# Two heads at a time: separate turned maxima and shifts for the first four heads of a graph network's attention, with new instruction orders

## The chip, the cores and the metric

The kernel runs on one Trainium2 chip, on all 8 of its cores, one program per core with its own two of the sixteen graphs. The metric is the device time in microseconds of the slowest core. Engines: TensorE (PE) multiplies matrices into PSUM, VectorE (DVE), ScalarE (ACT) and GpSimd (POOL) work on tiles of 128 partitions, SyncE (SP) issues transfers.

## What is computed

x is (16, 512, 128), adj (16, 512, 512) with ones at a rate of 1 in 256. Four layers follow each other, each with a residual and a normalisation:

```python
x = _layernorm(x + _L0_gnn_ref(x, adj, ...))   # transformer block, 8 heads, masked by the graph
x = _layernorm(x + _L1_gnn_ref(x, adj, W, a))  # graph attention, one head
x = _layernorm(x + _L2_gnn_ref(x, ..., adj, ...))  # relations 1..4 of adj
x = _layernorm(x + _L3_gnn_ref(x, ..., adj, adj))  # two graph convolutions with elu
```

The change touches the attention of the first layer:

```python
allowed = (adj > 0) | (jnp.swapaxes(adj, 1, 2) > 0) | eye
scores = jnp.einsum('bhqd,bhkd->bhqk', q * scale, k)
scores = jnp.where(allowed[:, None], scores, -jnp.inf)
attn = jax.nn.softmax(scores, axis=-1)
ctx = jnp.einsum('bhqk,bhkd->bhqd', attn, v)
```

## The kernel before

A core works on two graphs, written @0 and @1. Each engine runs a list that is written out by hand (PE_PROGRAM L75, ACT_PROGRAM L105, DVE_PROGRAM L130, POOL_PROGRAM L166, SP_PROGRAM L171); a piece is named role.what.number@graph, the engine takes the pieces strictly in this order, and semaphores hold it where its data isn't ready.

The attention of one graph has 8 heads and 4 tiles of 128 nodes, so 32 score tiles of 128x512. It goes in two passes over the scores.

- **S** (PE L631 to L642, two tiles a piece): scores by query, a 64-row matmul each. VectorE (L1119 to L1132) adds the mask `barred` and takes each row's maximum into `maxima`, one instruction a tile. In the list of VectorE S.n is one tile, in that of PE two.
- **M** (PE L643 to L649, ACT L922 to L927): the maxima of four heads are turned and copied, negated, into `shift`. M.0 needs the sixteen tiles of heads 0 to 3, M.1 those of heads 4 to 7.
- **T** (PE L650 to L674, two heads of one key tile a piece): scores by key, with the shift added by a second matmul (rows of `hot`), and for some slots the mask added by a third. A slot is one key tile of four heads. ScalarE (L928 to L934) takes the exponential of each tile into `probs`, four buffers of one slot each.
- **mask** (POOL L1396 to L1401): for the slots in MASKED (L59) GpSimd multiplies each tile of a slot by `allowed` (built by VectorE, L1104), head by head.
- **V** (PE L675 to L692): a slot's four tiles times the values into C_bank; V.0 to V.3 are heads 0 to 3, then ScalarE copies the bank (**C**, L935 to L940).

S, M and T tiles share a ring of five PSUM banks in the order of PE's list (L469 to L500): a use waits until the use five before it has been read. The banks outside of it hold the projections (**proj**, PE L580 to L595: q, k and v of graph 1 are made during graph 0's attention), the spread of q and k to 64 rows a head (**spread**) and the later layers. VectorE also builds graph 0's mask tile by tile (bmax, blt, bdiag), graph 1's in one go (**barred**, L1090 to L1103), the relation masks (**rel_mask**, L1245 to L1254) and the edge mask of the graph attention (**no_edge**, L1070 to L1077). **mid** pieces are the rest of the first layer and the graph attention, **late** pieces the last two layers; graph 0's run beside graph 1's attention, and graph 1's beside graph 0's late pieces. **mid.x** (POOL L1402 to L1413) adds biases to x for the residual of L1172 to L1180. SP (L531 to L545) loads in list order: xT of graph 1 waits for the first code tile, the late weights for graph 1's codes; x has no wait. GpSimd loads graph 1's codes when xT of graph 1 is there (L1346).

Of the kernel before, what the change touches and what calls it, by code (L numbers as in the profile page):

```python
# [56 lines left out]


# [10 lines left out]
def order(text):  # L69
# [16 lines left out]
    mid.ff2.2@0 mid.ff2.3@0 attn.T.7@1 attn.V.1@1 attn.T.8@1 attn.T.9@1 attn.V.2@1 attn.T.10@1 mid.turn_y1.0@0
    mid.turn_y1.1@0 attn.T.11@1 mid.gat_right.0@0 attn.T.12@1 attn.T.13@1 mid.gat_right.1@0 attn.V.3@1 attn.T.14@1
    attn.T.15@1 mid.gat_h.0@0 mid.gat_h.1@0 attn.V.4@1 attn.V.5@1 attn.V.6@1 attn.V.7@1 mid.gat_turn.0@0
    mid.gat_turn.1@0 mid.gat_sum.0@0 mid.gat_sum.1@0 mid.gat_turn.2@0 mid.turn_ctx.1@1 mid.turn_ctx.0@1
    mid.gat_turn.3@0 mid.gat_sum.2@0 mid.turn_back.0@1 mid.gat_sum.3@0 mid.wo.0@1 mid.turn_back.1@1 late.agg.0@0  # L90
    mid.wo.1@1 late.agg.1@0 mid.turn_z.0@1 late.aggb.0@0 mid.ff1.0@1 late.aggb.1@0 mid.ff1.1@1 mid.turn_z.1@1
    mid.ff2.0@1 mid.ff2.1@1 mid.ff1.2@1 mid.ff1.3@1 late.agg.2@0 mid.ff2.2@1 mid.ff2.3@1 late.agg.3@0 late.aggb.2@0
    late.aggb.3@0 late.rel.0@0 late.rel.1@0 late.rel.2@0 late.rel.3@0 mid.turn_y1.0@1 mid.turn_y1.1@1
    mid.gat_right.1@1 late.turn_y3.0@0 mid.gat_right.0@1 late.turn_y3.1@0 late.near1.0@0 late.root.0@0 mid.gat_h.0@1
    mid.gat_h.1@1 late.near1b.0@0 late.near1b.1@0 late.near1.1@0 mid.gat_turn.0@1 mid.gat_turn.1@1 late.near_w.1@0
    late.near_w.0@0 mid.gat_sum.0@1 mid.gat_turn.2@1 mid.gat_sum.1@1 late.turn_h1.1@0 late.turn_h1.0@0 late.near2.0@0
    late.near2b.0@0 late.near2.1@0 late.near2.2@0 late.near2b.1@0 mid.gat_turn.3@1 late.near2b.2@0 late.near2.3@0
    mid.gat_sum.2@1 mid.gat_sum.3@1 late.near2b.3@0 late.root.1@0 late.near_w.3@0 late.near_w.2@0 late.agg.0@1
    late.agg.1@1 late.agg.2@1 late.aggb.0@1 late.aggb.1@1 late.rel.0@1 late.agg.3@1 late.rel.1@1 late.aggb.2@1
    late.aggb.3@1 late.rel.2@1 late.rel.3@1 late.turn_y3.0@1 late.turn_y3.1@1 late.near1b.0@1 late.near1.0@1  # L100
# [5 lines left out]
    next.proj.2@0 next.proj.0@1 attn.M.0@0 next.proj.1@1 attn.T.0@0 attn.T.1@0 attn.T.2@0 next.spread.0@1 attn.T.3@0  # L106
    next.spread.1@1 attn.T.4@0 attn.T.5@0 next.spread.2@1 attn.T.6@0 attn.T.7@0 attn.T.8@0 attn.T.9@0 attn.T.10@0
    attn.T.11@0 next.spread.3@1 attn.T.12@0 attn.T.13@0 attn.T.14@0 attn.M.1@0 attn.T.15@0 next.proj.2@1 attn.T.16@0
    attn.T.17@0 attn.T.18@0 attn.T.19@0 prep.fold.0@0 attn.T.20@0 attn.T.21@0 attn.C.0@0 attn.T.22@0 attn.T.23@0
    attn.T.24@0 attn.T.25@0 attn.T.26@0 attn.T.27@0 attn.T.28@0 attn.T.29@0 attn.T.30@0 attn.T.31@0 attn.M.0@1  # L110
# [1384 lines left out]
```

## Time and profile before

| | |
|---|---|
| median of 3 runs | 189.66 us (188.78 to 193.86) |
| profiled execution | 191.04 us |
| its slowest core (core 1), first to last instruction | 189.2 us |
| spans of the cores | 185.6 to 189.2 us |
| busy: PE, DVE, ACT, POOL | 165.6, 146.6, 113.5, 77.2 us |

The profile is one execution, shown for its slowest core. Times in the rows are microseconds from the span's start. In a timeline row stand start, duration, engine, source line, operation, output<-inputs, shapes, count and, in brackets, the idle time before it with what ended it. PE is the matmul part of TensorE, PEld its weight loads; the end of a matmul is modelled, and consecutive matmuls overlap.

### The profile page before, as it was taken

The page shows a single profiled execution, that of the slowest core. Times are in us where ns is not written, and L with a number is a line of the kernel's source. Part 1 is how long each engine was busy: PE and PEld are TensorE (multiplying, and loading weights), DVE is VectorE, ACT ScalarE, POOL GpSimd, SP SyncE. Part 2 cuts the span into 40 slices and gives each one's busy share as a digit, 9 for nine tenths or more (in the row PEclk, how much of TensorE's full clock was granted, in tenths as well). Part 3 has the DMA queues.
Part 4 walks back from the last instruction along what each step waited for, and adds up shares of the span by engine and source line. Part 5 has one row for each costly group of instructions (what it writes and reads, how often), then busy time and mean ns, then how long its engine had stood idle before and what let it go on. Part 6 is the DMA issues. An engine that isn't in the chain of part 4 may idle for free.

```text
span 189.2 us, 3088 instructions; the slowest of 8 cores (185.6 to 189.2 us)
## 1 busy us (share of the span) xinstructions
PE 165.6 (88%) x988; PEld 101.0 (53%) x988; DVE 146.6 (77%) x457; ACT 113.5 (60%) x265; POOL 77.2 (41%) x90
## 2 busy tenths in 40 slices
...
DMA packets 2464, 5.99 MB, mean 32 GB/s; under 512 B 400, under 2 KB 912, under 8 KB 2192
## 3 DMA queue, kind: packets, MB, share of 16 engines
...
q1 hardware_dynamic: 1584, 3.43, 5.3%
...
## 4 chain that ended last, share of the span: by engine, by line
PE 61%; DVE 20%; issue 8%; ACT 5%; POOL 4%; DVEq 0%; ACTq 0%; POOLq 0%
PE C_bank L688 6%; POOL probs L1400 4%; DVE stats L1141 4%; PE A_pair L563 3%; DVE state L1157 3%; PE ring_pair L569 3%; PE ring_pair L640 2%; PE ring_pair L663 2%; PE C_bank L813 2%; DVE moments L1146 2%; PE A_pair L730 2%; PE ring_pair L739 2%; PE B_bank L663 2%; PE B_bank L813 2%; PE A_pair L585 2%
## 5 line engine op out<-in xcount | busy, mean ns | idle before, releaser
L1400 POOL TENSOR_TENSOR probs<-probs,allowed 128x512 f32<-128x512 f32 x40 | 45.4, 1166 | 25.8 <-ACT probs L933 24.6
L1130 DVE CUSTOM_DVE_ANT_0 ring_pair<-ring_pair,barred 128x512 f32<-128x512 f32 x26 | 18.5, 710 | 3.0 <-PE B_bank L640 1.2
L933 ACT ACTIVATE probs<-ring_pair 128x512 f32<-128x512 f32 x27 | 16.3, 602 | 6.3 <-PE ring_pair L673 4.6
L1130 DVE CUSTOM_DVE_ANT_0 B_bank<-B_bank,barred 128x512 f32<-128x512 f32 x24 | 16.6, 716 | 3.6 <-PE ring_pair L640 2.0
L933 ACT ACTIVATE probs<-B_bank 128x512 f32<-128x512 f32 x25 | 14.4, 596 | 5.7 <-PE B_bank L673 3.0
L688 PE MATMUL C_bank<-probs,values 128*32 128x512 f32 x128 | 16.4, 602 | 0.4 <-POOL probs L1400 0.4
L1430 POOL TENSOR_TENSOR skip<-state,rows 128x512 f32<-128x512 f32 x2 | 3.0, 1494 | 32.5 <-DVE state L1157 32.5
L640 PE MATMUL ring_pair<-k_pack,q_pack 64*128 64x512 f32 x26 | 12.9, 501 | 2.8 <-DVE maxima L1130 1.9
L1027 ACT ACTIVATE log_var<-moments,eps_tile 128x2 f32<-128x2 f32 x24 | 7.1, 295 | 13.0 <-DVE moments L1146 12.9
L1157 DVE TENSOR_SCALAR state<-state,moments,rstd 128x128 f32<-128x128 f32 x40 | 13.6, 383 | 1.6 <-ACT rstd L1030 0.8
L663 PE MATMUL ring_pair<-q_pack,k_pack 64*128 64x512 f32 x27 | 13.3, 494 | 0.4 <-DVE maxima L1130 0.2
L1141 DVE BATCH_NORM_STATS2 stats<-state 128x6 f32<-128x128 f32 x48 | 11.4, 281 | 0.5
L667 PE MATMUL ring_pair<-shift,hot 64*128 64x512 f32 x27 | 11.4, 421 | 0.0
L1130 DVE CUSTOM_DVE_ANT_0 ring_one<-ring_one,barred 128x512 f32<-128x512 f32 x14 | 10.0, 715 | 0.4 <-PE ring_pair L640 0.4
L663 PE MATMUL B_bank<-q_pack,k_pack 64*128 64x512 f32 x25 | 9.9, 491 | 0.2 <-ACT shift L926 0.2
L640 PE MATMUL B_bank<-k_pack,q_pack 64*128 64x512 f32 x24 | 9.7, 497 | 0.4 <-DVE maxima L1130 0.4
L640 PEld LDWEIGHTS ring_pair<-k_pack,q_pack 64*128 64x128 f32 x26 | 5.1, 195 | 8.1 <-DVE maxima L1130 5.2
L1130 DVE DVE_READ_ACCUMULATOR2_ANT maxima<- 128x1 f32 x64 | 9.0, 141 | 0.0
L1426 POOL CAST q_pack<-codes 128x2048 fp32r<-128x2048 bf16 x2 | 4.2, 2090 | 10.4 <-DVE codes L1261 10.4
L933 ACT ACTIVATE probs<-ring_one 128x512 f32<-128x512 f32 x12 | 7.3, 607 | 1.9 <-PE ring_one L673 1.7
L667 PE MATMUL B_bank<-shift,hot 64*128 64x512 f32 x25 | 8.3, 409 | 0.0
L663 PEld LDWEIGHTS ring_pair<-q_pack,k_pack 64*128 64x128 f32 x27 | 5.3, 196 | 5.5 <-issue 2.1
...
## 6 DMA issues: line engine op xcount, KB each, us to landing
...
```

The costliest lines, as they stand in the source:

```text
L563: last = nc.tensor.matmul(nat(dst)[:, t, :], srcT[:, t * P:(t + 1) * P], wt, start=True, stop=True)
L640: nc.tensor.matmul(bank_of(g, "S", i), pair_of(q_packs, g, h)[:, t * P:(t + 1) * P], pair_of(k_packs, g, h), start=True, stop=True, tile_p ...
L663: nc.tensor.matmul(bank, pair_of(k_packs, g, h)[:, kt * P:(kt + 1) * P], pair_of(q_packs, g, h), start=True, stop=False, tile_position=pla ...
L667: last = nc.tensor.matmul(bank, hot[at, half, :], shift[g][grp][at, :], start=False, stop=on_pool, tile_position=place_of(h))
L688: last = nc.tensor.matmul(C_bank[j * SLOT:(j + 1) * SLOT, :], values[g][:, kt, grp * GROUP + j, :], probs[n % 4][:, j, :], start=(kt == 0) ...
L813: last = nc.tensor.matmul(nat(Y)[:, t, :], agg_T[g][n][:, t * P:(t + 1) * P], w("rel", (RELATION[n] - 1) * P, RELATION[n] * P), start=(n = ...
L933: nc.scalar.activation(probs[slot % 4][:, j, :], bank_of(g, "T", n), ACT.Exp, scale=SCALE).then_inc(exped, 1)
L1027: nc.scalar.activation(third(log_var[g][:, ts(h)]), moments[g][:, ts(h), 1:2], ACT.Ln, bias=eps_tile[:, :]).then_inc(log_ready[role], 1)
L1130: nc.vector.tensor_tensor_reduce(out=bank, in0=bank, in1=barred[g][:, t, :], scale=1.0, scalar=-3e38, op0=ALU.add, op1=ALU.max, accum_out= ...
L1141: last = nc.vector.bn_stats(stats[g][:, t, :], state[g][:, t, :])
L1157: last = nc.vector.tensor_scalar(rows_t, rows_t, moments[g][:, t, 0:1], rstd[g][:, t:t + 1], ALU.subtract, ALU.mult)
L1400: nc.gpsimd.tensor_tensor(probs[n % 4][:, j, :], probs[n % 4][:, j, :], allowed[:, n % TILES, :], ALU.mult).then_inc(masked, 1)
```

## The change

For graph 0 the first four heads become two units of two heads, each with its own turned maxima and shift; heads 4 to 7 stay one unit, and so do both fours of graph 1. S tiles go unit by unit. The T pieces of graph 0's first four heads go pair by pair over the key tiles: all four key tiles of heads 0 and 1, then of heads 2 and 3; their exponentials follow that order, the masks and V keep theirs and wait for the exponential that they need. One M more runs on PE and ACT, one memset more on POOL. All five lists are redone; the start of PE's and POOL's and SP's are shown, the other places are named below. On VectorE rel_mask.0@0 moves from after S.17@1 to before S.16@0, rel_mask.1@0 from before S.31@1 into barred@1, no_edge.0@0 from before S.31@1 to after S.16@1, and allowed@1 from after S.19@1 to after S.17@1. On PE M.1@1 moves ahead of ff2.1@0, on ACT C.1@1 from after gat_exp.2@0 to after gat_exp.0@0, and on PE turn_ctx.1@1 and turn_ctx.0@1 from after gat_turn.2@0 to after gat_turn.0@0. From late.agg.0@1 on the lists differ in a few neighbours.

```diff
+UNITS = (((0, 1), (2, 3), (4, 5, 6, 7)), ((0, 1, 2, 3), (4, 5, 6, 7)))
+UNIT_AT = (0, len(UNITS[0]))
+SCORES = [[(h, t) for unit in UNITS[g] for t in range(TILES) for h in unit] for g in range(GRAPHS)]
+SCORES_OF = [[TILES * sum(len(unit) for unit in UNITS[g][:u + 1]) for u in range(len(UNITS[g]))] for g in range(GRAPHS)]
+UNIT_OF = [{h: (u, k) for u, unit in enumerate(UNITS[g]) for k, h in enumerate(unit)} for g in range(GRAPHS)]
+PROBS = [[(kt, grp * GROUP + 2 * half + e) for grp in range(GROUPS)
+          for kt, half in ([(kt, half) for half in range(2) for kt in range(TILES)] if g == 0 and grp == 0 else
+                           [(kt, half) for kt in range(TILES) for half in range(2)])
+          for e in range(2)] for g in range(GRAPHS)]
+PROB_AT = [{at: i for i, at in enumerate(PROBS[g])} for g in range(GRAPHS)]
...
 PE_PROGRAM = order("""
-    attn.S.0@0 attn.S.1@0 attn.S.2@0 attn.S.3@0 attn.S.4@0 attn.S.5@0 next.proj.2@0 attn.S.6@0 next.proj.0@1
-    attn.S.7@0 next.proj.1@1 attn.M.0@0 attn.S.8@0 attn.T.0@0 attn.T.1@0 next.spread.0@1 attn.S.9@0 attn.S.10@0
-    next.spread.1@1 attn.T.2@0 attn.S.11@0 next.spread.2@1 attn.T.3@0 attn.S.12@0 attn.V.0@0 attn.T.4@0 attn.S.13@0
-    next.spread.3@1 attn.T.5@0 attn.S.14@0 attn.V.1@0 attn.S.15@0 attn.T.6@0 attn.T.7@0 attn.M.1@0 next.proj.2@1
-    attn.T.8@0 attn.S.0@1 attn.V.2@0 attn.T.9@0 attn.S.1@1 prep.fold.0@0 attn.T.10@0 attn.S.2@1 attn.V.3@0 attn.T.11@0
...
+    attn.S.0@0 attn.S.1@0 attn.S.2@0 attn.S.3@0 next.proj.2@0 next.proj.0@1 attn.S.4@0 attn.S.5@0 attn.M.0@0
+    next.proj.1@1 attn.T.0@0 attn.S.6@0 attn.T.1@0 attn.S.7@0 attn.T.2@0 attn.T.3@0 attn.S.8@0 attn.M.1@0
+    next.spread.0@1 attn.T.4@0 attn.S.9@0 next.spread.1@1 attn.S.10@0 attn.T.5@0 attn.S.11@0 next.spread.2@1
+    attn.S.12@0 attn.V.0@0 next.spread.3@1 attn.S.13@0 attn.T.6@0 attn.S.14@0 next.proj.2@1 attn.S.15@0 attn.T.7@0
+    attn.V.1@0 attn.M.2@0 attn.V.2@0 attn.V.3@0 attn.T.8@0 attn.S.0@1 prep.fold.0@0 attn.T.9@0 attn.S.1@1 attn.T.10@0
...
 POOL_PROGRAM = order("""
-    next.adj.0@1 attn.mask.0@0 attn.mask.1@0 attn.mask.2@0 attn.mask.4@0 attn.mask.5@0 attn.mask.6@0 mid.x.0@0
-    attn.mask.0@1 mid.x.0@1 mid.x1.0@0 attn.mask.2@1 mid.x1.1@0 late.ones.0@0 attn.mask.4@1 attn.mask.6@1
-    late.ones.0@1 mid.x1.0@1 mid.y2.0@0 mid.x1.1@1 mid.y2.0@1
+    next.adj.0@1 attn.mask.0@0 attn.mask.1@0 attn.mask.2@0 attn.mask.4@0 attn.mask.5@0 attn.mask.6@0 attn.mask.0@1
+    mid.x.0@0 mid.x1.0@0 mid.x1.1@0 attn.mask.2@1 mid.x.0@1 late.ones.0@0 attn.mask.4@1 attn.mask.6@1 late.ones.0@1
+    mid.x1.0@1 mid.x1.1@1 mid.y2.0@0 mid.y2.0@1
 """)
 SP_PROGRAM = order("""
-    next.xT.0@1 prep.weights.0@0 attn.x.0@1 attn.x.0@0 late.store.0@0 late.store.1@0 late.store.0@1 late.store.1@1
+    attn.x.0@1 next.xT.0@1 prep.weights.0@0 attn.x.0@0 late.store.1@0 late.store.0@0 late.store.0@1 late.store.1@1
...
                 if what == "M":
-                    pe.wait_ge(maxed, g * 32 + 16 * (n + 1))
+                    pe.wait_ge(maxed, g * SCORE_TILES + SCORES_OF[g][n])
...
                 if what == "T":
-                    slot, half = divmod(n, 2)
-                    grp, kt = divmod(slot, TILES)
-                    if kt == 0 and half == 0:
-                        pe.wait_ge(shift_ready, g * 2 + (grp + 1))
-                        if grp == 0:
+                    kt, first = PROBS[g][2 * n]
+                    grp, half = first // GROUP, first % GROUP // 2
+                    slot = grp * TILES + kt
+                    unit, _ = UNIT_OF[g][first]
+                    row_of = UNIT_OF[g][first][1] // 2
+                    if kt == 0:
+                        pe.wait_ge(shift_ready, UNIT_AT[g] + (unit + 1))
+                        if first == 0:
...
-                        pe.wait_ge(exped, g * SCORE_TILES + GROUP * (n + 1))
+                        pe.wait_ge(exped, g * SCORE_TILES + PROB_AT[g][kt, grp * GROUP + GROUP - 1] + 1)
...
                     for j in range(GROUP):
-                        pool.wait_ge(exped, g * SCORE_TILES + GROUP * n + (j + 1))
+                        pool.wait_ge(exped, g * SCORE_TILES + PROB_AT[g][n % TILES, n // TILES * GROUP + j] + 1)
```

## Rows read from the trace of the kernel before

**Rows 1.** Page, part 1: busy us, share of the span, instructions.
```profile
PE 165.6 (88%) x988; PEld 101.0 (53%) x988; DVE 146.6 (77%) x457; ACT 113.5 (60%) x265; POOL 77.2 (41%) x90
```
**Rows 2.** Stages of core 1: stretch, length, busy by engine, clock, DMA share, GB/s.
```profile
12.00:28.00 16.00, 13.69 (x34) 6.09 (x34) 13.97 (x43) 4.29 (x9) 3.45 (x8) 0.68 0.71 170
28.00:50.00 22.00, 19.79 (x128) 10.40 (x126) 19.26 (x48) 17.05 (x34) 17.89 (x16) 1.00 0.14 55
...
70.00:90.00 20.00, 19.03 (x121) 11.43 (x120) 18.04 (x53) 12.36 (x31) 11.47 (x12) 1.00 0.00 1
```
**Rows 3.** Timeline, 12 to 28 us: reductions, slow matmuls, the first M.
```profile
12.68 0.70 DVE L1130 CUSTOM_DVE_ANT_0 ring_pair<-ring_pair,barred 128x512 f32<-128x512 f32 x1 [0.76 <-POOL shift L1387]
...
17.54 0.79 PE L640 MATMUL ring_pair<-k_pack,q_pack 64*128 64x512 f32 x1
...
19.20 2.07 PE L563 MATMUL A_pair<-wts,x_turned 128*128 128x128 f32 x8
...
25.08 0.70 DVE L1130 CUSTOM_DVE_ANT_0 B_bank<-B_bank,barred 128x512 f32<-128x512 f32 x1 [0.93 <-PE ring_pair L640]
...
26.68 1.06 PE L647 MATMUL ring_one<-wts,maxima 128*66 128x128 f32 x4
```
**Rows 4.** Timeline, 28 to 46 us: the first T, the masks.
```profile
28.43 0.50 PE L663 MATMUL B_bank<-q_pack,k_pack 64*128 64x512 f32 x1 [0.25 <-ACT shift L926]
...
29.94 13.50 POOL L1400 TENSOR_TENSOR probs<-probs,allowed 128x512 f32<-128x512 f32 x12 [14.12 <-ACT probs L933]
45.60 4.55 POOL L1400 TENSOR_TENSOR probs<-probs,allowed 128x512 f32<-128x512 f32 x4 [2.17 <-ACT probs L933]
```
**Rows 5.** Core 5: span; its stage from 12 to 28 us; all its masks.
```profile
core 5: 185.6 us, clock 0.965
...
12.00:28.00 16.00, 13.55 (x42) 6.50 (x44) 15.52 (x47) 5.25 (x10) 3.21 (x9) 0.79 0.66 155
...
L1400 POOL TENSOR_TENSOR probs<-probs,allowed x40: 1147/1157/1288, 27.9 to 99.2; 128x512 f32<-128x512 f32 x40
```
**Rows 6.** Page, part 3: SP's queue; timeline: the first mask tile's last step.
```profile
q1 hardware_dynamic: 1584, 3.43, 5.3%
...
11.36 0.56 DVE L1089 TENSOR_TENSOR barred<-barred,not_self 128x128 bf16<-128x128 bf16 x1
```
**Rows 7.** Timeline, 41 to 48 us: graph 1's mask, T.8, first reduction of graph 1.
```profile
41.96 2.56 DVE L1092 TENSOR_TENSOR barred<-codes 128x2048 bf16<-128x2048 bf16 x1
...
44.04 0.49 PE L663 MATMUL ring_pair<-q_pack,k_pack 64*128 64x512 f32 x1
...
47.10 0.70 DVE L1130 CUSTOM_DVE_ANT_0 ring_pair<-ring_pair,barred 128x512 f32<-128x512 f32 x1 [0.22 <-PE ring_one L640]
```
**Rows 8.** Timeline, 59 to 81 us: x and masks on GpSimd; residual and large masks on VectorE.
```profile
59.72 0.47 POOL L1407 TENSOR_TENSOR ff_bias<-rows 128x128 f32<-128x128 f32 x1
60.26 1.28 POOL L1409 TENSOR_TENSOR skip<-x_b,rows 128x512 f32<-128x512 f32 x1
...
60.79 1.31 DVE L1253 TENSOR_SCALAR is_rel<-codes 128x2048 f16<-128x2048 bf16 x1
...
64.42 4.51 POOL L1400 TENSOR_TENSOR probs<-probs,allowed 128x512 f32<-128x512 f32 x4 [1.19 <-DVE allowed L1108]
...
69.07 0.42 DVE L1179 TENSOR_TENSOR state<-A_pair,skip 128x256 f32<-128x256 f32 x1
...
78.88 1.17 DVE L1076 TENSOR_SCALAR barred<-codes 128x2048 bf16<-128x2048 bf16 x1
...
79.97 0.68 DVE L1253 TENSOR_SCALAR is_rel<-codes 128x2048 f16<-128x2048 bf16 x1
```
**Rows 9.** Timeline, 103 to 120 us: V.4 to V.7, their copy, a wait of TensorE.
```profile
103.75 3.64 PE L688 MATMUL C_bank<-probs,values 128*32 128x512 f32 x32
...
110.31 0.59 ACT L940 ACTIVATE ctx_T<-C_bank 128x512 f32<-128x512 f32 x1
...
119.94 0.44 PE L557 MATMUL ring_pair<-wts,state 128*128 128x128 f32 x2 [1.02 <-DVE state L1157]
```

More of the change, by code:

```diff
@@ L86 @@
[L86 to L100, printed above, removed]
@@ new lines @@
+    mid.turn_ctx.1@1 mid.turn_ctx.0@1 mid.gat_turn.1@0 mid.turn_back.1@1 mid.gat_sum.0@0 mid.turn_back.0@1
+    mid.gat_sum.1@0 mid.gat_turn.2@0 mid.wo.0@1 mid.gat_turn.3@0 mid.gat_sum.2@0 mid.gat_sum.3@0 mid.wo.1@1
+    late.agg.0@0 late.agg.1@0 mid.turn_z.0@1 late.aggb.0@0 mid.ff1.0@1 mid.turn_z.1@1 mid.ff1.1@1 mid.ff2.0@1
+    mid.ff1.2@1 mid.ff2.1@1 mid.ff1.3@1 late.aggb.1@0 mid.ff2.2@1 mid.ff2.3@1 late.agg.2@0 late.agg.3@0 late.aggb.2@0
+    late.rel.0@0 late.aggb.3@0 late.rel.1@0 mid.turn_y1.0@1 late.rel.2@0 late.rel.3@0 mid.gat_right.0@1
@@ L105 @@
 ACT_PROGRAM = order("""
[L106 to L110, printed above, removed]
@@ L126 @@
-    late.agg.0@1 late.rstd.2@0 late.agg.1@1 late.rstd.3@0 late.agg.2@1 late.agg.3@1 late.rstd.0@1 late.rstd.1@1
-    late.high.0@1 late.high.1@1 late.y3.0@1 late.near.0@1 late.near.1@1 late.elu.0@1 late.elu.1@1 late.part1.0@1
-    late.part1.1@1 late.h1.0@1 late.near.2@1 late.near.3@1 late.elu.2@1 late.elu.3@1 late.rstd.2@1 late.rstd.3@1
+    next.proj.2@0 attn.M.0@0 next.proj.0@1 next.proj.1@1 attn.T.0@0 attn.T.1@0 attn.T.2@0 attn.T.3@0 attn.T.4@0
+    attn.T.5@0 attn.T.6@0 attn.T.7@0 attn.M.1@0 next.spread.0@1 attn.T.8@0 attn.T.9@0 next.spread.1@1 attn.T.10@0
@@ new lines @@
+    mid.gat_turn.1@0 mid.gat_exp.2@0 mid.back.0@1 mid.gat_exp.3@0 mid.gat_turn.2@0 mid.gat_turn.3@0 mid.rstd.6@0
+    mid.high.0@0 mid.rstd.7@0 mid.rstd.0@1 mid.high.1@0 mid.rstd.1@1 mid.z.0@1 late.agg.0@0 mid.ff1.0@1 mid.z.1@1
+    mid.ff1.1@1 mid.ff1.2@1 mid.ff1.3@1 mid.rstd.2@1 late.agg.1@0 late.degree.0@0 mid.rstd.3@1 late.agg.2@0
+    mid.rstd.4@1 late.agg.3@0 mid.rstd.5@1 mid.y1.0@1 late.degree.0@1 late.rstd.0@0 mid.y1.1@1 late.rstd.1@0
+    late.high.0@0 late.high.1@0 late.y3.0@0 mid.score.0@1 mid.score.1@1 late.near.1@0 mid.gat_exp.0@1 late.near.0@0
@@ new lines @@
+    mid.score.2@1 mid.gat_exp.1@1 mid.score.3@1 mid.h.0@1 mid.h.1@1 late.elu.0@0 mid.gat_turn.0@1 mid.gat_turn.1@1
+    late.part1.0@0 late.elu.1@0 mid.gat_exp.2@1 late.part1.1@0 mid.gat_exp.3@1 mid.gat_turn.2@1 late.near.2@0
+    mid.rstd.6@1 mid.gat_turn.3@1 late.h1.0@0 late.near.3@0 mid.high.0@1 mid.rstd.7@1 late.elu.2@0 mid.high.1@1
+    late.elu.3@0 late.agg.0@1 late.agg.1@1 late.rstd.2@0 late.rstd.3@0 late.agg.2@1 late.agg.3@1 late.rstd.0@1
+    late.rstd.1@1 late.high.0@1 late.high.1@1 late.y3.0@1 late.near.0@1 late.near.1@1 late.elu.0@1 late.elu.1@1
@@ L666, in attention @@
                         at = slice(e * ROWS_A_HEAD, (e + 1) * ROWS_A_HEAD)
-                        last = nc.tensor.matmul(bank, hot[at, half, :], shift[g][grp][at, :], start=False, stop=on_pool,
+                        last = nc.tensor.matmul(bank, hot[at, row_of, :], shift[g][unit][at, :], start=False, stop=on_pool,
                                                 tile_position=place_of(h))
```

135 lines of the change are left out of this document (72 added, 63 removed).

## The prediction

> **What bounds the kernel now.** I read the page's busy shares first: TensorE is busy for 88% of the span, VectorE for 77% [rows 1]. The table of stages tells where: from 28 to 50 us and from 70 to 90 us TensorE has a matmul in flight nearly always (19.79 of 22, 19.03 of 20 us) and VectorE is as full (19.26, 18.04); the early stretch with something to win is 12 to 28 us, where the mean granted clock is 0.68 [rows 2].
>
> The timeline of that stretch shows why. The first reduction of a score tile starts at 12.68; at 17.54 a matmul takes 0.79 us (the granted clock fell from 2.4 to 1.2 GHz after TensorE had waited for VectorE's reductions); a projection then takes 2.07 us; the maxima of four heads are turned at 26.68, when all sixteen reductions are through [rows 3]. Only then come the first key-wise scores (28.43) and GpSimd's first mask (29.94), after GpSimd has idled 14.12 us; twelve masks take 13.50 us, 1.125 each, and the next four begin at 45.60 [rows 4].
>
> The cores are an experiment that nobody had to make. Core 5 had a clock of 0.79 in 12 to 28 us where core 1 had 0.68; its first mask began at 27.9, 2.0 us earlier, and its span is 185.6 against 189.2 us [rows 2, 5]. So what is won before 30 us reaches the end.
>
> **The change part by part.** The sum is made against the profiled execution: 191.04 us, a span of 189.2 with 1.84 around it. The median shown is 189.66, lower by 1.38; differences are carried over to it unchanged.
>
> *The loads.* x of graph 1 (256 KB) moves to the front of SP's queue, ahead of xT of graph 1 and, through the waits, of the second graph's codes and the late weights. That queue's 3.43 MB cost 5.3% of sixteen engines over 189.2 us, 10.0 us [rows 6], so 256 KB cost about 0.75 us of all engines. What could be late is the first code tile; its mask ends at 11.36 + 0.56 = 11.92 [rows 6] and the first reduction starts at 12.68, 0.76 later. I take 0, with 0.75 as the other end. The Trainium skill (Trainium Kernel Development and Optimization, Key Constraints) says that transfers issued from SP, ScalarE and GpSimd all run on the same sixteen engines and interleave, so a second queue is no second path; this speaks against the early load. By it the codes come later by the load's share, an estimate of +0.75 in the worst case. Rival 3 prices this from the rows.
>
> *Two units for four heads.* M.0 now needs 8 reductions. Between 12.68 and 24.15 (25.08 less the 0.93 idle [rows 3]) VectorE made 14 reductions, 0.65 us apart, and three mask steps: 11.47 - 9.1 leaves 0.79 for each step. Eight and three take 7.6 us: ready at about 20.4, against 26.5. But TensorE's order puts proj.2@0, ScalarE's copy of it (0.60), proj.0@1, S.4 and S.5 ahead of M.0, then proj.1@1 ahead of T.0, and a waiting one holds all behind it. S.3's last tile can be issued when its bank is free, near 15.9. At 1.2 GHz, with 2.05 for each projection and for the smaller steps the distances between neighbouring starts in the same timeline: proj.2@0 to 18.1, copy to 18.9, proj.0@1 to 20.95, S.4 and S.5 at 0.43 each to 21.8, M.0 (0.87) to 22.7, proj.1@1 to 24.7. VectorE runs out of tiles at 20.3, gets S.8's at about 21.9 (a reduction starts 1.0 us after a slow matmul), runs out again at 24.5, and gets the tiles of S.6, queued behind T.0, at 26.6. With *allowed* (0.60) set ahead of the last two reductions the sixteenth ends at 29.8, M.1 at 30.4. spread.0@1 stands before T.4 and needs two more VectorE steps (0.68 each): T.4 at 31.9. From T to its mask is 1.51 us (28.43 to 29.94 [rows 4]), so GpSimd's third mask comes at 33.4. In the kernel before it came at 29.94 + 2.25 = 32.2. At 2.4 GHz each TensorE step halves and the same count gives 30.0, against 30.1 on core 5. So the first eight exponentials start some 4 to 6 us earlier, yet the masks, which go head by head within a key tile, win nothing behind the second one: -0.1 to +1.2.
>
> *Behind it.* The ten masks left of slots 0 to 2 take 11.25 us. V.2 needs the last of them, and V.2 and V.3 (0.9 us each, as the four in [rows 9]) now stand ahead of T.8, which started at 44.04 [rows 7]. Slow clock: 33.4 + 11.25 = 44.65, T.8 at 46.6. Fast clock: M.2 decides; 27.8 for the second unit, 1.31 for the relation mask now ahead of S.16 [rows 8], 12.9 for sixteen reductions as before, M.2 from 42.1 to 42.6, T.8 at 44.5. VectorE then builds graph 1's mask (41.96 to 46.9 before) with a second relation mask (0.68 to 1.31) put in: S.0@1 at 48 to 50.7 instead of 47.10 [rows 7]. S.1@1 needs the first bank that this frees, T.10 is queued behind S.1@1, so the slot of T.10 comes 0.2 to 2.7 us late. I take +1.3, the middle, since the cores lie between the two clocks. The added M (0.44 us at full clock), its copy (0.59, as the copy in [rows 9]) and one memset, under GpSimd's idle time, are in this count or free.
>
> *x on GpSimd.* mid.x.0@0 needs 1.82 us up to the sum that the residual waits for (59.72 to 61.54) and ran before mask.0@1, at 64.42 [rows 8]. Now it comes behind those four masks. Ahead of *allowed* of graph 1, which released them, stand two reductions and a relation mask fewer (2.6 us) and the edge mask (1.17) more: 64.42 + 1.3 - 1.4 = 64.3 for the first mask, 68.8 for the end of the four (4.51), 70.6 for the sum. The residual ran at 69.07 [rows 8]: +1.5. The lateness of 1.3 lies beside this, so the two are one term, **+1.5**, from +0.2 to +4.4 (rival 2).
>
> *Given back.* Between there and M.1@1 VectorE has 1.85 us less (edge mask 1.17, relation mask 0.68 [rows 8]) and ff2.1 (0.9 us) is behind M.1@1. TensorE is the fuller one in that stage [rows 2], so I take the 0.9 that leaves its queue: **-0.9** (0 to -1.85). The new orders from 82 to 104 us I set to 0, within 1.0 either way: the normalisation chain that TensorE waits for is the same.
>
> *The end of attention.* V.7@1 ended at 107.4 (103.75 + 3.64), but ScalarE copied its result at 110.31, behind five steps of the graph attention [rows 9]. C.1@1 moves ahead of those, to about 107.6, and graph 1's turns ahead of the second gat_turn. TensorE later waits 1.02 us for graph 1's state [rows 9]. I count that wait gone: **-1.0** (0 to -1.5). Graph 0's steps slip instead and have the relation matmuls behind them. From late.agg.0@1 on the order is the old one but for a few neighbours: 0.
>
> Sum: +1.5 - 0.9 - 1.0 = -0.4. Against 191.04 that is 190.6; against the median, **189.3 us**, no change that could be measured.
>
> **The rivals.** *1, faster: the clock.* If the T steps between 20 and 28 us bring TensorE back to 2.4 GHz sooner, every core does what core 5 did: 3.6 us less span [rows 5], and 1.0 at the end of attention: -4.6, 185.1 us. For it: TensorE gets key-wise scores some 4 us earlier. Against: it still waits for VectorE between 13 and 16 us, where the clock fell, and longer than before, since the mask steps are drawn ahead; and the slowest core counts.
>
> *2, slower: GpSimd's order multiplies the delay.* If the slots are 2.7 us late and *allowed* of graph 1 comes as late as they do, mask.0@1 starts at 67.1, the four end at 71.6, and x is summed at 73.4 instead of being long done: the residual of graph 0 waits 4.4 us, and VectorE stands still with S.24@1 behind it: 194.1 us. It decides when the first mask of graph 1 starts later than about 66 us. For it: x was hidden before and is not now. Against: less work stands ahead of *allowed*.
>
> *3, the early load delays the codes* by 0.75 us and all reductions with them; the rest is as forecast: +0.35, 190.0 us.
>
> **How the numbers follow.** Forecast 0.47, rival 3 0.08, rival 1 0.24, rival 2 0.21. Two per cent are 3.8 us, about what a measurement of this kernel can tell from no change; rival 1 is faster by more, rival 2 slower by more, the forecast and rival 3 are within. The forecast's own range, from its terms, is 187 to 191.5; the range for 8 in 10 reaches to both rivals, 184.8 to 194.1.
>
> **What would show it.** Right: a first mask near 25 us, GpSimd idle behind its second mask until 30 to 33.4, VectorE waiting before the ninth and the thirteenth reduction, T.8 at 44.5 or later, C.1@1 close behind V.7@1. A third mask before 29 us, or T.8 before 44, would refute the middle terms; x summed later than 72 us is rival 2; a first reduction at 13.4 is rival 3. The likeliest ways to be wrong are a granted clock that differs from core to core, and the new orders between 82 and 160 us.

## The result, and the profile after

The kernel became slower. Median of 4 runs 196.53 us (194.5 to 197.6) against 190.26 us for the kernel before (4 runs): ratio 1.032, 95% interval 1.017 to 1.047. Some executions fall into a slower state of the chip, one of the four here on either side, and the ratios and all medians below leave these out (here 195.76 against 189.66). The forecast of 189.3 was 6.5 us too low, and the time lies beyond the range. The profiled execution took 194.5 us, with a span of 192.7 on its slowest core. No core is spared: in the kernel before the medians of the two dies were 187.8 and 186.8 us; now, from the list of cores:

```profile
core 7: 192.7 us, clock 0.951
die 0 (median of its cores): 192.3 us, clock 0.949
die 1 (median of its cores): 191.8 us, clock 0.955
```

The table of stages of the slowest core (columns as in [rows 2]) and page, part 1:

```profile
12.00:28.00 16.00, 13.20 (x45) 6.46 (x43) 13.82 (x42) 7.39 (x15) 5.33 (x12) 0.79 0.61 105
...
90.00:110.00 20.00, 15.66 (x90) 6.00 (x90) 13.10 (x42) 14.07 (x32) 6.78 (x6) 0.83 0.00 1
```
```profile
PE 163.6 (85%) x992; PEld 99.0 (51%) x992; DVE 145.4 (75%) x457; ACT 114.8 (60%) x266; POOL 77.6 (40%) x91
```

TensorE and VectorE are busy for 2.0 and 1.2 us less than in [rows 1]: the time came as waiting. In 12 to 28 us the mean granted clock is 0.79 where core 1 had 0.68 [rows 2], as much as the fast core 5 had [rows 5], and the span is 3.5 us longer all the same. From 90 to 110 us TensorE is busy for only 15.66 us, against 17.79 before at the same mean clock:

```profile
90.00:110.00 20.00, 17.79 (x102) 8.49 (x101) 13.10 (x39) 14.87 (x33) 9.71 (x9) 0.83 0.00 1
```

GpSimd's masks and what TensorE and VectorE do around them (timeline, 26 to 50 us; answers to [rows 4, 7]):

```profile
26.76 0.69 DVE L1124 TENSOR_SCALAR allowed<-barred 128x2048 bf16<-128x2048 bf16 x1
27.54 2.27 POOL L1417 TENSOR_TENSOR probs<-probs,allowed 128x512 f32<-128x512 f32 x2 [10.49 <-DVE allowed L1124]
29.79 0.63 PE L659 MATMUL ring_pair<-wts,maxima 128*66 128x128 f32 x4
32.77 12.20 POOL L1417 TENSOR_TENSOR probs<-probs,allowed 128x512 f32<-128x512 f32 x10 [2.96 <-ACT probs L949]
45.02 1.92 PE L703 MATMUL C_bank<-probs,values 128*32 128x512 f32 x16 [2.00 <-POOL probs L1417]
46.04 0.62 DVE L1118 TENSOR_TENSOR barred<-barred,not_self 128x128 bf16<-128x128 bf16 x4
46.88 0.50 PE L678 MATMUL ring_one<-q_pack,k_pack 64*128 64x512 f32 x1
48.45 13.45 POOL L1417 TENSOR_TENSOR probs<-probs,allowed 128x512 f32<-128x512 f32 x12 [3.48 <-ACT probs L949]
```

The first two masks come early, then GpSimd stands for 2.96 us until the second turned maxima (29.79) have become exponentials. The ten others end at 44.97, where the twelve ended at 43.44 before [rows 4]. V.2 waits for them (2.00), and T.8 behind it starts at 46.88 instead of 44.04 [rows 7]. Further on, answers to [rows 8, 9] and the wait of TensorE in the middle of the span:

```profile
64.52 4.52 POOL L1417 TENSOR_TENSOR probs<-probs,allowed 128x512 f32<-128x512 f32 x4 [2.62 <-ACT probs L949]
70.91 0.42 DVE L1196 TENSOR_TENSOR state<-A_pair,skip 128x256 f32<-128x256 f32 x1 [0.23 <-POOL skip L1426]
...
91.90 2.41 DVE L1174 TENSOR_SCALAR state<-state,moments,rstd 128x128 f32<-128x128 f32 x2
91.96 2.26 POOL L1417 TENSOR_TENSOR probs<-probs,allowed 128x512 f32<-128x512 f32 x2 [2.12 <-ACT probs L949]
94.36 0.69 PE L569 MATMUL A_pair<-wts,state 128*128 128x128 f32 x2 [4.21 <-DVE state L1174]
97.10 1.83 PE L703 MATMUL C_bank<-probs,values 128*32 128x512 f32 x8
99.53 0.44 PE L569 MATMUL A_pair<-wts,state 128*128 128x128 f32 x2
101.01 4.52 POOL L1417 TENSOR_TENSOR probs<-probs,allowed 128x512 f32<-128x512 f32 x4 [6.79 <-ACT probs L949]
...
108.99 0.60 ACT L956 ACTIVATE ctx_T<-C_bank 128x512 f32<-128x512 f32 x1 [0.29 <-PE C_bank L703]
121.83 0.44 PE L569 MATMUL ring_pair<-wts,state 128*128 128x128 f32 x2 [0.80 <-DVE state L1174]
```

The same turns of y1 before the change, on its slowest core, with VectorE's normalising steps ahead of them:

```profile
91.46 1.29 DVE L1157 TENSOR_SCALAR state<-state,moments,rstd 128x128 f32<-128x128 f32 x4
92.09 0.44 PE L557 MATMUL A_pair<-wts,state 128*128 128x128 f32 x2 [1.69 <-DVE state L1157]
92.80 0.69 PE L557 MATMUL A_pair<-wts,state 128*128 128x128 f32 x2 [0.28 <-DVE state L1157]
98.44 4.51 POOL L1400 TENSOR_TENSOR probs<-probs,allowed 128x512 f32<-128x512 f32 x4 [3.31 <-ACT probs L933]
```

TensorE's wait ahead of the first turn grew from 1.69 to 4.21 us, the second turn moved from 92.80 to 99.53, because T.11@1, V.3@1 and T.12@1 now stand between the two, and the last four masks of graph 1 from 98.44 to 101.01. Of the 2.5 us by which the wait grew, 1.8 are VectorE's: in after the two steps at 91.90 take 2.41 us beside two masks (91.96), and the next two, at 95.70 with no mask beside them, 0.60, while before the change all four took 1.29, with masks only just before and just after them. Two places lose time, then: the front, up to T.8, and the stretch that I had set to 0.

### The profile page after: what moved, and what is told of

Its sections match the earlier page's. It is cut to its first block and busy times, and to the rows that moved or that the text cites. A ratio compares the mean times of both kernels' runs of the same rounds, so it can differ in the third digit from the quotient of the medians.

```text
span 192.5 us, 3103 instructions; the slowest of 8 cores (191.3 to 192.7 us)
## 1 busy us (share of the span) xinstructions
PE 163.4 (85%) x992; PEld 99.0 (51%) x992; DVE 145.1 (75%) x457; ACT 114.9 (60%) x266; POOL 77.6 (40%) x91
## 5 line engine op out<-in xcount | busy, mean ns | idle before, releaser
L1417 POOL TENSOR_TENSOR probs<-probs,allowed 128x512 f32<-128x512 f32 x40 | 46.1, 1190 | 29.1 <-ACT probs L949 18.4
L1147 DVE CUSTOM_DVE_ANT_0 B_bank<-B_bank,barred 128x512 f32<-128x512 f32 x25 | 17.4, 715 | 2.5 <-PE B_bank L652 2.1
L949 ACT ACTIVATE probs<-ring_pair 128x512 f32<-128x512 f32 x25 | 15.0, 599 | 3.3 <-PE ring_pair L688 1.4
L1174 DVE TENSOR_SCALAR state<-state,moments,rstd 128x128 f32<-128x128 f32 x40 | 14.4, 407 | 2.8 <-ACT rstd L1046 2.5
L652 PE MATMUL ring_pair<-k_pack,q_pack 64*128 64x512 f32 x25 | 11.8, 472 | 1.7 <-DVE maxima L1147 1.5
L678 PE MATMUL ring_pair<-q_pack,k_pack 64*128 64x512 f32 x25 | 11.7, 467 | 0.2 <-DVE maxima L1147 0.2
L682 PE MATMUL ring_pair<-shift,hot 64*128 64x512 f32 x25 | 9.9, 396 | 0.0
L652 PE MATMUL B_bank<-k_pack,q_pack 64*128 64x512 f32 x25 | 8.7, 483 | 0.0
L569 PE MATMUL A_pair<-wts,state 128*128 128x128 f32 x16 | 3.5, 315 | 6.0 <-DVE state L1174 6.0
L703 PEld LDWEIGHTS C_bank<-probs,values 128*32 128x32 f32 x128 | 3.0, 110 | 8.9 <-issue 5.0
```

Source lines behind the costliest of these rows:

```text
L652: nc.tensor.matmul(bank_of(g, "S", i), pair_of(q_packs, g, h)[:, t * P:(t + 1) * P], pair_of(k_packs, g, h), start=True, stop=True, tile_p ...
L678: nc.tensor.matmul(bank, pair_of(k_packs, g, h)[:, kt * P:(kt + 1) * P], pair_of(q_packs, g, h), start=True, stop=False, tile_position=pla ...
L682: last = nc.tensor.matmul(bank, hot[at, row_of, :], shift[g][unit][at, :], start=False, stop=on_pool, tile_position=place_of(h))
L703: last = nc.tensor.matmul(C_bank[j * SLOT:(j + 1) * SLOT, :], values[g][:, kt, grp * GROUP + j, :], probs[n % 4][:, j, :], start=(kt == 0) ...
L949: nc.scalar.activation(probs[slot % 4][:, j, :], bank_of(g, "T", n), ACT.Exp, scale=SCALE).then_inc(exped, 1)
L1147: nc.vector.tensor_tensor_reduce(out=bank, in0=bank, in1=barred[g][:, t, :], scale=1.0, scalar=-3e38, op0=ALU.add, op1=ALU.max, accum_out= ...
```

## The experiments

Each time is a median; the ratio is against the kernel before on the same chip, with its 95% interval. "Old" means the list of the kernel before.

| run | what it is | us | ratio |
|---|---|---|---|
| e1 | split alone, old lists behind | 197.28 | 1.045 (1.037 to 1.053) |
| e2 | unsplit, new lists from 43 us | 193.02 | 1.019 (1.015 to 1.023) |
| e7 | unsplit, new lists from 43 to 82 us | 190.32 | 1.004 (1.000 to 1.007) |
| e8 | after up to 82 us, old behind | 194.08 | 1.024 (1.019 to 1.030) |
| e3 | after, old from 82 to 108 us | 193.97 | 1.024 (1.019 to 1.028) |
| e4 | after, old from 108 us | 195.43 | 1.033 (1.025 to 1.040) |
| e9 | e8, allowed early | 194.38 | 1.026 (1.018 to 1.034) |
| e10 | e9, masks by pair | 191.50 | 1.013 (1.004 to 1.022) |
| e12 | e10, S.4, S.5 ahead of a projection | 191.68 | 1.013 (1.008 to 1.018) |
| e13 | e10, S.4 to S.7 ahead of T.0 | 196.49 | 1.036 (1.028 to 1.043) |
| e18 | e10, T.8 ahead of V.2 | 190.81 | 1.005 (1.001 to 1.008) |
| e16 | after, allowed early, masks by pair | 194.49 | 1.026 (1.021 to 1.031) |
| e5 | after, turns of y1 together | 198.14 | 1.048 (1.041 to 1.055) |
| e6 | after, ff2 and third residual first | 197.14 | 1.035 (1.024 to 1.046) |
| e11 | e5 and e6 | 198.35 | 1.048 (1.042 to 1.053) |
| e14 | after, VectorE old from 82 to 108 us | 197.40 | 1.042 (1.034 to 1.050) |
| e15 | after, TensorE and ScalarE old there | 194.9 | one run left (all four: 194.9 to 198.0), no ratio |
| e17 | e11 and e14 | 197.62 | 1.041 (1.032 to 1.049) |

**Which part: e1 to e4, e7, e8.** Edits: lists alone, cut and joined.

```diff
 e1: UNITS; PE, ACT, DVE as after to M.2@0 / S.31@0 (without rel_mask.0@0), then old; POOL, SP old
 e2: no UNITS; PE, ACT, DVE old to proj.2@1 / S.31@0, then after; POOL after; SP old
 e3: after; PE ff1.3@0..V.7@1, ACT M.1@1..T.31@1, DVE S.31@1..el.1@0 old
 e4: after; PE from V.7@1, ACT from T.31@1, DVE from el.1@0 old
```

> The split of the first four heads and the orders of after up to the last reduction of graph 0 (first M.2@0), with x's early load, the early relation mask and GpSimd's list undone, and every list behind that as in the kernel before. Theory A (the redone orders behind the split cost the 6 us): the front is as in after, T.8 between 44.0 and 46.9, but V.2 and V.3 no longer stand ahead of T.8, so 189 to 191.5 us, within 1% of before. Theory B (the split itself costs it, since the masks gain little and slot 4's tiles come later): 194 to 197 us, slower by over 2%, as after. Theory C (each holds about half): 192.5 to 193.5.

> The kernel before, unsplit, up to the second M, and from there the lists of after on all engines (V.2 and V.3 ahead of T.8, x behind the first masks of graph 1, middle and end as in after). Theory A (orders): 193 to 197 us, slower than before by 2 to 3.5%. Theory B (split): 189 to 191 us, as before. Theory C: 192 to 193.5.

> After, with the order of the kernel before on TensorE, ScalarE and VectorE between M.1@1 and V.7@1 (about 82 to 108 us): feed-forward steps ahead of T.7@1, both turns of y1 next to each other, the third residual ahead of the fourth. Theory A1 (of the orders it is this stretch that costs most, TensorE's wait of 4.2 us at 90 us and the clock of 1.2 GHz behind it): 2 to 3.5 us less than after, 193 to 194.5 us, and the wait ahead of the turn of y1 back to about 1.7 us. Theory A2 (the end costs most): within 1 us of after, 195.5 to 197.5. Theory B: as A2.

> After, with the order of the kernel before on TensorE, ScalarE and VectorE from the end of V.7@1 (about 108 us) on; C.1@1 comes behind five steps of the graph attention again. Theory A1 (the middle costs most): within 1 us of after, 195.5 to 197.5, or 1 us slower as the head start of the last copy is lost. Theory A2 (the end costs most): 2.5 to 4 us less than after, 192.5 to 194. Theory B: within 1 us of after.

My first theory, that the redone orders cost everything, fell with e1: the split alone is no faster than after. Its rows (slowest core) also show something that I had not looked for:

```profile
45.08 4.60 POOL L1417 TENSOR_TENSOR probs<-probs,allowed 128x512 f32<-128x512 f32 x4 [0.30 <-ACT probs L949]
45.36 4.39 DVE L1118 TENSOR_TENSOR barred<-barred,not_self 128x128 bf16<-128x128 bf16 x4
49.97 0.70 DVE L1147 CUSTOM_DVE_ANT_0 B_bank<-B_bank,barred 128x512 f32<-128x512 f32 x1 [0.22 <-DVE barred L1118]
50.78 0.79 PE L652 MATMUL B_bank<-k_pack,q_pack 64*128 64x512 f32 x1 [4.00 <-DVE maxima L1147]
```

Beside four masks of GpSimd VectorE needs 4.39 us for four small steps that take 0.62 us in after, where V.2 and V.3 ahead of T.8 hold those masks back to 48.45. TensorE then waits 4.00 us. The Trainium skill (SBUF — State Buffer, "SBUF: two separate sides") says that VectorE and GpSimd share one pair of SBUF ports under an exclusive lock, that a VectorE instruction with two SBUF inputs takes part in it against a GpSimd instruction that reads SBUF, and that whoever starts first keeps the pair for the whole instruction. The rows agree: each of the four steps has two such inputs and took about as long as one mask (1.15 us).

So in the next pair both kernels have the new order of 43 to 82 us, with and without the split, and the old lists behind:

```diff
 e7: e2 with PE, ACT, DVE old again from ff1.3@0 / M.1@1 / S.31@1
 e8: after with PE, ACT, DVE old from the same three places
```

> The kernel before, unsplit, with the lists of after only from the second M up to M.1@1 (about 43 to 82 us) and its own lists behind that. Read from the medians of the orders-alone run, where the copy for M.1@1 came 1.1 us earlier than in the kernel before. Theory A (what the orders cost lies wholly behind 82 us): 188 to 189.5 us, up to 1 us faster than before. Theory D (those orders gain at M.1@1 what is taken back in the stretch behind, because the masks on GpSimd meet the normalisation of y1 at another place): 190 to 192 us.

> After up to M.1@1 (split, early load, new order of GpSimd and of V.2 and V.3), and the lists of the kernel before on TensorE, ScalarE and VectorE behind that. From the medians of the profiles, M.1@1's copy is 0.6 to 2 us later than before and the old lists behind add nothing: 190.5 to 192 us, 0.5 to 1.3% slower than before, if the split's front costs only what shows at M.1@1. If the old lists don't fit the new front (masks of GpSimd beside the normalisations): 193 to 195.

e8 against e7 is the split, together with the early load and the early relation mask: 1.0242 / 1.0039, 2.0% or 3.8 us. e2 against e7 is the new lists behind 82 us: 1.5%, 2.7 us. e7 against before is the new order in between: 0.4%. e3 is at 1.024 as e8 is, and e4 at 1.033 with after at 1.032: what the new lists behind 82 us cost lies ahead of 108 us, and the new end, with the earlier copy of the last context, shows neither gain nor cost, within intervals of about 1 us or more to either side.

**The split's 3.8 us: e9, e10, e16.** Masks and products V on the slowest cores of e7 and e8:

```profile
28.87 13.93 POOL L1401 TENSOR_TENSOR probs<-probs,allowed 128x512 f32<-128x512 f32 x12 [12.69 <-ACT probs L934]
42.94 1.92 PE L689 MATMUL C_bank<-probs,values 128*32 128x512 f32 x16
44.79 0.49 PE L664 MATMUL ring_pair<-q_pack,k_pack 64*128 64x512 f32 x1
```
```profile
29.13 2.28 POOL L1418 TENSOR_TENSOR probs<-probs,allowed 128x512 f32<-128x512 f32 x2 [12.54 <-DVE allowed L1125]
34.37 12.20 POOL L1418 TENSOR_TENSOR probs<-probs,allowed 128x512 f32<-128x512 f32 x10 [2.97 <-ACT probs L950]
46.63 3.58 PE L704 MATMUL C_bank<-probs,values 128*32 128x512 f32 x16 [2.02 <-POOL probs L1418]
50.15 0.50 PE L679 MATMUL ring_one<-q_pack,k_pack 64*128 64x512 f32 x1
```

Unsplit, the twelve masks run without a gap and end at 42.80; split, the third starts at 34.37, the last ends at 46.57, and T.8 starts 5.4 us later. 1.7 of these are a fall of the clock during V.2 on this core, below; by the medians of the eight cores T.8 is 3.0 us later. To tell why the masks are late:

```diff
 e9 : DVE  ... attn.S.7@0 +next.allowed.0@0 ... attn.S.13@0 -next.allowed.0@0
 e10: e9 and
+MASKS = [[(slot, j) for js in ((0, 1), (2, 3)) for slot in (0, 1, 2) for j in js]
+         + [(slot, j) for slot in (4, 5, 6) for j in range(GROUP)], ...
-                    for j in range(GROUP):
+                    for slot, j in MASKS[g][first:first + GROUP]:
 e16: the same two edits on after
```

> The split front with the old lists behind 82 us (the run of 194.08 us), and one move: VectorE builds allowed of graph 0 right after the eighth reduction, not behind the fourteenth. Theory G (the masks' late end in the split front comes from the gate of allowed on the first mask): the first mask about 1 to 2.5 us earlier, the twelfth 1 us or more earlier, 192.5 to 193.3 us. Theory H (it comes from the third mask, which waits for the second turned maxima): first mask earlier, third mask still 4.5 us or more behind it, the twelfth within 0.5 us of where it was; 193.7 to 194.5 us.

> As the run before, and GpSimd takes the first twelve masks pair by pair as the exponentials come: heads 0 and 1 of three key tiles, then heads 2 and 3 (the products V wait for the count that this order gives). Theory H: six masks before the second turned maxima, no idle time behind the second mask, the twelfth mask at 39.5 to 41.5 instead of 43.6, V.2 no longer waiting for GpSimd, T.8 set by M.2 near 44: 2 to 2.5 us less than the run of 194.08, 191.5 to 192.2 us. Theory I (the last reduction of graph 0, 1.9 us later in the split, sets T.8 as much as the masks): 0.5 to 1.2 us less, 192.9 to 193.6.

> After with all its orders, and two edits alone: allowed of graph 0 right after the eighth reduction, and GpSimd's first twelve masks pair by pair. If the loss of the front and that of the later orders add up: 2 to 3 us less than after, 193.5 to 194.7 us, T.8 2 to 3 us earlier. If the later orders take it back (their waits for the masks of graph 1 set the time there): 195.5 to 196.7.

```profile
26.43 2.27 POOL L1418 TENSOR_TENSOR probs<-probs,allowed 128x512 f32<-128x512 f32 x2 [10.27 <-ACT probs L950]
32.91 12.21 POOL L1418 TENSOR_TENSOR probs<-probs,allowed 128x512 f32<-128x512 f32 x10 [4.22 <-ACT probs L950]
```
```profile
28.15 11.70 POOL L1422 TENSOR_TENSOR probs<-probs,allowed 128x512 f32<-128x512 f32 x10 [11.20 <-ACT probs L953]
41.36 2.27 POOL L1422 TENSOR_TENSOR probs<-probs,allowed 128x512 f32<-128x512 f32 x2 [1.50 <-ACT probs L953]
45.41 1.92 PE L707 MATMUL C_bank<-probs,values 128*32 128x512 f32 x16
```

In e9 (first fence) the first mask no longer waits for *allowed*, but the gap behind the second only grows, from 2.97 to 4.22, and the time stays. In e10 (second fence) ten masks run without a gap, V.2 no longer waits, and 2.6 us are back by the medians, 2.1 by the ratios: theory H. The intervals of e8 and e10 overlap a little, but that of e18, which builds on e10 below, lies clear of e8's. On after the same two edits give 1.3 us by the medians, 1.2 by the ratios (e16); the loss of the front and that of the later lists seem to add up, though the intervals are too wide to prove it.

**What is left of the front: e12, e13, e18.**

```diff
 e12: PE  S.3 proj.2@0 S.4 S.5 M.0 proj.0@1 T.0 S.6 T.1 S.7 proj.1@1 T.2 T.3 S.8 M.1
 e13: PE  S.3 S.4 S.5 proj.2@0 S.6 M.0 proj.0@1 S.7 T.0 T.1 proj.1@1 S.8 M.1 T.2 T.3
 e12 and e13: ACT  proj.1@1 behind T.3;  e13: ACT  M.1 behind it;  DVE  allowed behind S.9
 e18: PE  M.2@0 +T.8@0 +S.0@1 V.2@0 V.3@0 -T.8@0 -S.0@1;  ACT  C.0@0 behind T.17
```

> As the run with masks by pair, and TensorE issues S.4 and S.5 ahead of the projection proj.0@1, and proj.1@1 behind S.7, so that VectorE doesn't run out of score tiles at 21 us. Theory I: the sixteenth reduction up to 1.5 us earlier, the last one of graph 0 about 1 us earlier, T.8 about 1 us earlier, 0.7 to 1.5 us less than the run with masks by pair. Theory H: the masks no longer count there and the reductions are made up in a later gap: within 0.5 us of that run.

> As the run with masks by pair (191.50 us), but TensorE gives VectorE its score tiles first: S.4 to S.7 ahead of T.0, M.1 ahead of T.2. Theory I (what is left of the front's loss is that VectorE's sixteenth reduction comes at 27.6 us, not at 25.0, and with it the last one, the third turned maxima and T.8): sixteenth reduction at 25.5 to 26.5, the third shift of graph 0 at 42 to 42.5 instead of 43.3, 190.3 to 191.2 us. Theory H (only the masks counted): the masks now start a little later, 191.3 to 192.3.

> As the run with masks by pair (191.50 us), with T.8 and S.0@1 ahead of V.2 and V.3 again. If V.2 and V.3 in front still cost their 1.9 us: first exponential of slot 4 at 44.3 instead of 45.8, 190 to 191 us, no slower than before by more than 1%. If the earlier masks of slot 4 then meet the last steps of graph 1's mask on VectorE (each of its four small steps 0.14 to 1.1 us in the runs so far): no gain or slower, 191.5 to 194.

e12 changed nothing. e13 is a miss of my own: on the ring of five banks the pieces that I moved forward waited for VectorE (1.85, 0.99 and 1.05 us in 17 to 23 us), VectorE later stood 4.86 us at a stretch, and the time rose by 5 us; it doesn't test theory I. e18 put T.8 ahead again without the masks meeting the small steps (0.63 us): better than e10 by 0.7 us in the medians and by 1.6 in the ratios, whose intervals overlap. At 1.005 it is the best split kernel, no faster than before, and 0.1% from the unsplit e7. So with GpSimd's order and the place of T.8 put right the split costs nothing that could be measured, and the early load and the early relation mask, which e18 keeps, hold no visible part of the 3.8 us.

**What the lists behind 82 us cost: e5, e6, e11, e14, e15, e17.**

```diff
 e5 : PE  turn_y1.0@0 +turn_y1.1@0 T.11@1 V.3@1 T.12@1 -turn_y1.1@0;  ACT  +y1.0 +y1.1 T.22 T.23 C.0@1 -y1.0 -y1.1
 e6 : PE  ff2.1@0 +ff2.2@0 +ff2.3@0 T.7@1 -ff2.2@0 -ff2.3@0;  DVE  resid.3 with its statistics ahead of resid.4;  ACT  rstd.3 behind T.14
 e11: e5 and e6        e14: DVE S.31@1..el.1@0 old
 e15: PE ff1.3@0..V.7@1 and ACT M.1@1..T.31@1 old        e17: e11 and e14
```

> After, with two moves alone: TensorE turns the second half of y1 directly behind the first, and ScalarE copies both turned halves ahead of the exponentials of T.11@1 and of the third context copy, not behind them. Theory P (of the 2.5 us that the old middle gave back, the late copy of turned y1, 99.4 instead of 92.2 us, is the greater part): 1.5 to 2.5 us less than after, 194 to 195, with that copy at 96 to 97. Theory Q (the part that counts is the third residual, behind four key-wise pieces on TensorE and the fourth residual on VectorE): less than 0.8 us, 195.7 to 196.7.

> After, with one place alone: the last two feed-forward steps ahead of T.7@1 on TensorE, the third residual with its statistics ahead of the fourth on VectorE, its reciprocal ahead of three exponentials on ScalarE, as in the kernel before; the turns of y1 as in after. Theory P: less than 0.8 us off after, 195.7 to 196.7. Theory Q: 1.5 to 2.5 us less, 194 to 195, and TensorE's wait ahead of the first turn of y1 from 4.2 to about 2 us. If the first wait only moves on, to the copy behind V.3@1, both fall.

> After with both middle edits at once that alone gained nothing: the last two feed-forward steps and the third residual first, and both turns of y1 and their copies together ahead of T.11@1. Theory R (the chain of y1 has two places that each hold it, so that either repair alone only moves the wait): about what the whole old middle gave, 193.5 to 195 us. Theory S (neither place counts, it is the other moves of that stretch): 195.7 to 198.

> After with VectorE's list alone in its old order from M.1@1 to the graph attention's maxima: third residual and its statistics ahead of the fourth, the statistics of the sixth ahead of the application of the fifth. TensorE and ScalarE keep their new orders. Theory V (VectorE's order is the cost): 193.5 to 194.8 us. Theory W (TensorE's and ScalarE's is: V.3@1 and the turn of y1 in two pieces ahead of the graph attention's first products): 196 to 197.5.

> After with TensorE's and ScalarE's lists alone in the old order from M.1@1 to V.7@1, VectorE keeping its new one. Theory W: 193.5 to 194.8 us. Theory V: 196 to 197.5. If only both lists together give it back (each order fits its own partners), this run and the one before are both at 195.5 or more.

> After with the chain of y1 in its old order on all three engines: the last feed-forward steps first on TensorE, VectorE's whole old list of that stretch, both turns of y1 and their copies together. What stays new is where V.1@1 to V.4@1, the last key-wise pieces and the graph attention's h stand. Theory X (the chain alone is the cost, and every engine must have it): 193.5 to 194.8 us, TensorE waiting once, under 2 us, ahead of the turns. Theory Y (the products ahead of the graph attention's steps hold ScalarE and TensorE at the masks of graph 1): 196.5 to 198.5.

None of them is shown to be faster than after; e15's one run of 194.9 decides nothing. All three old lists at once (e3) came out 1.8 us below after by the medians and 1.6 by the ratios, in intervals that overlap; without the split the same stretch costs 2.7 us (e2 against e7), clear of the intervals. The two nearest neighbours are e3 and e17. They have the same list on VectorE and differ on TensorE in where M.1@1, V.1@1 to V.4@1 and two products of the graph attention stand, and on ScalarE in the copy of the context, two reciprocals of the normalisation, the copies of y1 and the last T pieces. Normalising steps, turns of y1, products V and masks, first e3, then e17:

```profile
91.34 2.42 POOL L1417 TENSOR_TENSOR probs<-probs,allowed 128x512 f32<-128x512 f32 x2 [3.07 <-ACT probs L949]
93.59 1.28 DVE L1174 TENSOR_SCALAR state<-state,moments,rstd 128x128 f32<-128x128 f32 x4
94.22 1.40 PE L569 MATMUL A_pair<-wts,state 128*128 128x128 f32 x4 [1.69 <-DVE state L1174]
100.57 4.58 POOL L1417 TENSOR_TENSOR probs<-probs,allowed 128x512 f32<-128x512 f32 x4 [3.31 <-ACT probs L949]
101.11 1.06 PE L703 MATMUL C_bank<-probs,values 128*32 128x512 f32 x8
```
```profile
93.49 4.67 POOL L1417 TENSOR_TENSOR probs<-probs,allowed 128x512 f32<-128x512 f32 x4 [3.08 <-ACT probs L949]
95.73 2.77 DVE L1174 TENSOR_SCALAR state<-state,moments,rstd 128x128 f32<-128x128 f32 x4
97.19 0.44 PE L569 MATMUL A_pair<-wts,state 128*128 128x128 f32 x2 [2.53 <-DVE state L1174]
98.56 0.69 PE L569 MATMUL A_pair<-wts,state 128*128 128x128 f32 x2 [0.93 <-DVE state L1174]
101.30 1.93 PE L703 MATMUL C_bank<-probs,values 128*32 128x512 f32 x8
105.22 4.67 POOL L1417 TENSOR_TENSOR probs<-probs,allowed 128x512 f32<-128x512 f32 x4 [7.05 <-ACT probs L949]
```

From the first turn to the last masks e3 needs 6.35 us, e17 8.03 (after: 6.65, with its second turn 5 us late). Two things differ. After the wait TensorE runs at 1.2 GHz in either (a key-wise matmul takes 0.80 us), and in e17 as in after V.3@1, set ahead of T.12 and of the graph attention's products, falls into that stretch and costs 1.93 instead of 1.06 us: that is the place of the products, theory Y. And e17 waits for y1 twice, 3.46 us together against 1.69 in e3. Most of that 1.77 us is VectorE's: its four steps take 1.28 us between the masks in e3 and 2.77 us beside four masks without a gap in e17.

The second runs through all the profiles. On every core of the ten kernels with all three old lists in this stretch (before, e1, e3, e7 to e10, e12, e13, e18) the four steps take 1.28 to 1.29 us together. In the ten others (after, e2, e4 to e6, e11, e14 to e17) they take 2.65 to 3.02, but for one core of e2 with 2.04. The lists of VectorE and of TensorE and ScalarE together decide whether masks meet these steps, and no partial repair kept them apart. No run moved the masks alone, or V.3@1 alone, so neither is shown to be the cause, and their shares stay open.

## Why the prediction was wrong

*Loads: right.* The first reduction started at 12.76 instead of 12.68. Rival 3 played no part.

*Two units, where the pieces go: right; what the masks gain: too hopeful.* M.0 came at 22.32 (22.7 predicted), M.1 at 29.79 (30.4), T.4 at 31.10 (31.9), the third mask at 32.77 (33.4). But those were the figures for a clock of 0.68; for 0.79, the clock of this core, I had 30.0, by halving TensorE's steps. The masks didn't follow the clock, and third mask against third mask e8 is 3.2 us behind e7 (28.87 plus two masks is 31.2), 2.6 by the medians of the cores. That answers rival 1 too: its clock came, its gain did not. The first mask came at 27.54, not near 25: *allowed* stands behind fourteen reductions, a wait that I had not listed. It cost nothing (e9).

*Behind it: the first step that failed.* I took +1.3, the middle between a slow and a fast clock, for the slots of heads 4 to 7, and let x on GpSimd cover it, +1.5 in all. T.8 was 2.84 us late, V.2 waited 2.00 us for the masks on every core whatever its clock, and the split's whole front costs 3.8 us to the end (e8 against e7). e8, which has all the terms up to 82 us, is 2.4% above before, some 4.6 us, where the sum has +0.6. With the masks in the split's order 2.1 us came back (e10), and with T.8 ahead of V.2 another 1.6 (e18), both by the ratios; together they are clear of the intervals, and nothing measurable is left. The rival that I gave 0.21 had the sign but another mechanism: the first mask of graph 1 came at 64.52, before its point of 66 us, and the residual waited 0.23 us, not 4.4.

*Given back: it came, but not to the split's credit.* M.1@1 came at 81.51, against 81.81 before. These are single executions, that of before 1.4 us above its median and that of after 1.3 below; between e7 and e8 the last score reduction of graph 1 is still 3.0 us apart (78.28 against 81.26, medians of the cores). The order between 43 and 82 us is what makes that up, and it does so without the split as well: in e7 T.8 is late too (44.79 against 44.04), and the time is that of before.

*82 to 104 us, "0, within 1.0 either way": the second step that failed.* It costs 1.8 us by the medians (after less e3), 1.6 by the ratios, 2.7 without the split (e2 less e7). I had compared only the chain that TensorE waits for, and neither what stands between its links nor what runs beside them: TensorE's wait grew from 1.69 to 4.21 with VectorE's steps beside masks, and V.3@1 stands between the two turns. Which of the two costs what stays open.

*The end of attention, -1.0: the third step that failed.* C.1@1 moved up by 1.3 us, from 110.31 [rows 9] to 108.99, but z of graph 1 was turned at 121.83 instead of 119.94 [rows 9]. Graph 1's first residual ran at 116.68, as before (116.72), but VectorE's list now has steps of graph 0 and graph 1's second residual ahead of its normalisation, which came at 120.69 instead of 118.59. The wait of 1.02 us became 0.80 and didn't go. e3 and e8, with the new and the old end, differ by 0.1 us: no gain that could be measured.

Together: 3.8 for the split, 1.6 to 2.7 for the stretch and 0.7 for the order between them (e7) are 6.1 to 7.2; 6.1 were measured (195.76 less 189.66). With 1.6 the parts add up to the whole by the way they were taken, with e3 and e8 at the same ratio; only the 2.7 without the split is a reading of its own.
